# Vision tower, one layer: attention's first tiles placed in early memory, and 15 instead of 14 weight pieces ahead of attention

## The chip, the cores and the metric

The kernel runs on one core of a Trainium2 chip. The metric is the device time of one execution in microseconds; the profile is one further execution, recorded by the hardware profiler. All times below are of the kernel before.

## What is computed

Images of 96 x 96 x 3, 64 of them, are cut into 36 patches each; with a class token that gives 64 x 37 = 2368 tokens of 256 values. The reference is, in short:

```python
h = tokens(x)              # LayerNorm, projection 768 -> 256, LayerNorm, class token, positions
h = h + attention(layernorm(h))
h = h + experts(layernorm(h))

# attention: 16 heads of 16, latent size 128
ct_q  = x @ Wd_q + b;   query = ct_q @ Wu_q + b + rope(ct_q @ Wq_r + b)
ct_kv = x @ Wd_kv + b;  key   = ct_kv @ Wu_k + b + rope(x @ Wk_r + b)
value = ct_kv @ Wu_v + b
out   = softmax(query @ key^T / sqrt(272)) @ value @ Wo + b

# experts: 8, the best 2 of a softmax router for each token, weighted
e(x) = layernorm(x + (gelu(x @ Wi + bi) * sigmoid(x @ Wg + bg)) @ Wo + bo) * gamma + beta
```

All of it is in float32. The expert products run as three products of rounded parts: each expert weight is split into a high part (rounded) and a low part (the rest).

## The kernel before, in words

Each engine has one program written out by hand; semaphores (`need`, `wait_ge`) order them. A wait stops everything behind it on the same engine.

**Tokens** (to about 124 us). 22 groups of three images (111 rows) are taken in 11 pairs. The normalised tokens are turned and lie in `x1T`, one view of the tile `work`. **Weight pieces**: the weights of six experts are split into 36 pieces of 512 KB. Piece q is loaded into `raw_part` (four buffers, L393), ScalarE rounds it into `hi_part` (three buffers, `round_part`, L691), GpSimd subtracts (`lower_part`, L575), and SP stores both parts (L399, L401) and loads piece q + 3. `parts(q)` on SP does these three DMAs. Pieces 0 to 8 are treated with the tokens.

**Projections** (93 to 158 us). Six chunks c: image c mod 3 of each group, first half of the groups (0 to 10) for c < 3, second half for c >= 3. A chunk is 10 units of TensorE, each a bank of 407 columns (L1394, L1399 from x1T; L1406, L1409 from the latents that ScalarE copies in `latents`, L750 and L752). VectorE applies the rotation in `rope_half` (L1000 to L1010), twice a chunk, for keys and queries; GpSimd adds the parts into `turned` (L589, L591), four buffers, in twelve halves m = 0 to 11. SP moves half m into the tiles `keys` and `queries` in another order of partitions (`move_turned`, L436: four DMAs, each 64 partitions of `turned` to 8 partitions). GpSimd may write half m only when move m - 4 has landed. Move 1 and all behind it wait until the last tokens are turned. Pieces 9 to 13 are treated here, by `PROJECT_PARTS`.

**Attention** (160 to 323 us). One loop on each engine, `phase3(s)`, with the stages of different groups side by side. In pass s TensorE does the scores of group s - 1 (L1438, from `q_blocks`, in which ScalarE lays the queries, L777, into a tile that GpSimd zeroed, L596 and L602), turns the probabilities of group s - 2 (L1448), makes the values of group s - 1 (L1466, from `lat_wide`, copied by GpSimd, L611), and so on. The softmax is the row maximum (L1068) and a subtraction (L1071) on VectorE, the exponential on ScalarE (L790), the sum and its inverse (L1082, L1084) on VectorE and the product on GpSimd (L622). VectorE's pass 2, group 1, first waits for all twelve moves (`turned_in`). Pieces 14 to 35 are treated here, one a pass: 22 of them. x2, the normalised result, is written by `norm_rows` (L1056) in three buffers and stored by `store_x2` (L456), eight passes behind. In pass 23 SP first issues the loads of expert 0 (`first_weights_0`, L470 to L476: three of 1 MB, and rows broadcast to 128 partitions), which also wait until all pieces are stored, then the next x2 store and the output rows (L483).

**Routing and experts** (323 us to the end). VectorE picks the experts (L1135 to L1149) and makes the slot tables (L1164 to L1210); TensorE counts (L1518, L1519), completes the split of expert 0's weights in between (L1507, L1508) and builds the table (L1534). Then the expert slots run, 44 of them.

`work` is free for other use once the projections no longer read x1T. Before, `probs`, `pT`, `shifted` and `x2` lie in it, while `lat_wide`, `q_blocks` and `v_blocks` lie where `rot` and `turned` were.

## Time and profile before

| | |
|---|---|
| median of 3 runs | 819.71 us (817.88 to 822.48) |
| the profiled execution | 821.0 us |
| its span | 819.2 us |
| mean granted TensorE clock | 0.958 |
| TensorE / VectorE / ScalarE / GpSimd busy | 747.8 / 564.9 / 456.1 / 401.8 us |
| DMA moved | 153.55 MB, mean 187 GB/s |

"PE" is TensorE, "PEld" its weight loads, "DVE" VectorE, "ACT" ScalarE, "POOL" GpSimd, "SPq" the queue of SyncE, which only issues DMAs. The clock is a share of full speed: 1.00 is 2.4 GHz and 0.50 is 1.2 GHz. "Idle before" is time in which the engine stood before the instruction, with what ended it. A DMA row of SP gives the time that its issue took, not the time to landing.

### The profile page before, as it was taken

The page shows a single profiled execution, that of the slowest core. Times are in us where ns is not written, and L with a number is a line of the kernel's source. Part 1 is how long each engine was busy: PE and PEld are TensorE (multiplying, and loading weights), DVE is VectorE, ACT ScalarE, POOL GpSimd, SP SyncE. Part 2 cuts the span into 40 slices and gives each one's busy share as a digit, 9 for nine tenths or more (in the row PEclk, how much of TensorE's full clock was granted, in tenths as well). Part 3 has the DMA queues.
Part 4 walks back from the last instruction along what each step waited for, and adds up shares of the span by engine and source line. Part 5 has one row for each costly group of instructions (what it writes and reads, how often), then busy time and mean ns, then how long its engine had stood idle before and what let it go on. Part 6 is the DMA issues. An engine that isn't in the chain of part 4 may idle for free.

```text
span 819.2 us, 17050 instructions
## 1 busy us (share of the span) xinstructions
PE 747.8 (91%) x4304; PEld 624.8 (76%) x4305; DVE 564.9 (69%) x1565; ACT 456.1 (56%) x931; POOL 401.8 (49%) x440
## 2 busy tenths in 40 slices
PE   4998789799999998899999999997999999999981
PEld 3776545489889886368888888886888888888871
DVE  1585897557888887867667667774677676667762
ACT  2375532188778774156566555664555566655540
POOL 5133257387665762031455545543455455545533
PEclk9999999979999999779999999999999999999995
DMA  9999726788778778536849217546212125841111
GB/s 298 345 369 387 281 98 206 271 282 285 248 236 257 253 239 301 220 89 258 316 125 378 52 28 283 154 163 242 45 26 32 22 37 179 277 124 28 28 20 14
DMA packets 51069, 153.55 MB, mean 187 GB/s; under 512 B 9700, under 2 KB 25188, under 8 KB 44596
## 3 DMA queue, kind: packets, MB, share of 16 engines
q1 hardware_dynamic: 39156, 125.54, 42.7%
q0 software_dynamic: 8448, 11.72, 8.1%
q10 hardware_dynamic: 3392, 15.47, 5.4%
q8 instruction: 27, 0.44, 0.2%
q14 instruction: 46, 0.38, 0.1%
HBM read 98.99 MB, written 48.71 MB: 180 GB/s over the span
## 4 chain that ended last, share of the span: by engine, by line
PE 68%; DMA 11%; DVE 9%; issue 4%; SPq 3%; POOL 2%; ACT 2%; ACTq 0%; POOLq 0%; DVEq 0%
PE banks L1572 9%; PE banks L1574 9%; PE banks L1573 9%; PE banks L1590 5%; PE banks L1591 5%; PE banks L1592 5%; PE banks L1581 4%; PE banks L1438 3%; PE banks L1466 3%; PE banks L1354 3%; PE banks L1476 3%; DMA raw_part<-expert_weights 3%; DMA up_sb<-weight_hi 2%; DMA up_sb<-expert_rows 2%; PE banks L1485 2%
## 5 line engine op out<-in xcount | busy, mean ns | idle before, releaser
L866 ACT ACTIVATE hid<-banks 128x512 f32<-128x512 f32 x88 | 52.7, 599 | 171.4 <-PE banks L1574 171.4
L1572 PE MATMUL banks<-up_sb,xsT_hi 128*128 x352 | 143.1, 407 | 5.5 <-issue 3.2
L1574 PE MATMUL banks<-up_sb,xsT_lo 128*128 x352 | 138.2, 392 | 0.0
L1573 PE MATMUL banks<-up_sb,xsT_hi 128*128 x352 | 137.7, 391 | 0.0
L1251 DVE SCALAR_TENSOR_TENSOR hid<-gate_sb,hid 128x512 f32<-128x512 f32 x88 | 74.7, 849 | 71.0 <-ACT gate_sb L867 69.6
L575 POOL TENSOR_TENSOR raw_part<-raw_part,hi_part 128x512 fp32r<-128x512 f32 x72 | 90.0, 1270 | 65.3 <-DVE resid L942 46.0
L1590 PE MATMUL banks<-down_sb,hidT_hi 128*128 x352 | 104.6, 297 | 2.7 <-ACT banks L861 2.6
L1591 PE MATMUL banks<-down_sb,hidT_hi 128*128 x352 | 100.8, 286 | 0.0
L1592 PE MATMUL banks<-down_sb,hidT_lo 128*128 x352 | 100.8, 286 | 0.0
L659 POOL TENSOR_TENSOR y_norm<-y_norm,down_sb 128x256 f32<-128x256 f32 x44 | 32.4, 736 | 121.6 <-DVE y_norm L1295 121.6
L667 POOL DMA_INDIRECT out<-y_out,x_token x44 | 70.4, 1599 | 37.3 <-POOL y_out L664 33.4
L1572 PEld LDWEIGHTS banks<-up_sb,xsT_hi 128*128 128x128 f32 x352 | 66.3, 188 | 17.8 <-issue 6.7
L1574 PEld LDWEIGHTS banks<-up_sb,xsT_lo 128*128 128x128 f32 x352 | 66.1, 188 | 14.8
L1573 PEld LDWEIGHTS banks<-up_sb,xsT_hi 128*128 128x128 f32 x352 | 66.5, 189 | 11.2 <-issue 0.2
L1354 PE MATMUL banks<-w_scaled,xT 128*111 128x257 f32 x264 | 62.7, 396 | 9.8 <-DVE z_sb L947 7.8
L1590 PEld LDWEIGHTS banks<-down_sb,hidT_hi 128*128 128x128 f32 x352 | 68.6, 195 | 3.3 <-issue 3.1
L1591 PEld LDWEIGHTS banks<-down_sb,hidT_hi 128*128 128x128 f32 x352 | 68.6, 195 | 0.0
L1592 PEld LDWEIGHTS banks<-down_sb,hidT_lo 128*128 128x128 f32 x352 | 68.5, 195 | 0.0
L1354 PEld LDWEIGHTS banks<-w_scaled,xT 128*111 128x111 f32 x264 | 47.5, 183 | 23.1 <-issue 9.3
L1256 DVE SCALAR_TENSOR_TENSOR hidT_lo<-banks,hidT_hi 128x512 fp32r<-128x512 f32 x88 | 60.0, 681 | 1.7 <-ACT hidT_hi L872 1.7
L854 ACT ACTIVATE banks<-up_sb 128x512 f32 x88 | 55.4, 629 | 4.9 <-issue 4.9
L1581 PE MATMUL banks<-const,hid 128*128 128x128 f32 x352 | 52.7, 272 | 4.6 <-DVE hid L1251 4.6
(215 smaller groups left out, 1698.8 us busy)
## 6 DMA issues: line engine op xcount, KB each, us to landing
raw_part<-expert_weights SPq DMA_DIRECT2D x36, 512.0 KB, 6.1
weight_hi<-hi_part SPq DMA_DIRECT2D x36, 512.0 KB, 5.4
weight_lo<-raw_part SPq DMA_DIRECT2D x36, 512.0 KB, 3.9
up_sb<-weight_hi SPq DMA_DIRECT2D x12, 1024.0 KB, 7.0
up_sb<-weight_lo SPq DMA_DIRECT2D x12, 1024.0 KB, 10.1
up_sb<-expert_rows SPq DMA_DIRECT2D x8, 1024.0 KB, 14.0
x_in<-patch_rows ACTq DMA_DIRECT2D x11, 672.0 KB, 8.7
xT<-patch_cols ACTq DMA_DIRECT2D x11, 666.0 KB, 8.3
```

The lines of the kernel that those rows point to most:

```text
L575: ins = pool.tensor_tensor(part.bitcast(f32r), part, hi_part[:, q % HI_BUFFERS, i * 512:(i + 1) * 512].bitcast(f32), ALU.subtract)
L667: pool.indirect_dma_start(out=out, out_offset=bass.IndirectOffsetOnAxis(ap=x_token[:, buf, :], axis=0), in_=y_out[:, par, :], in_offset=No ...
L1251: v.scalar_tensor_tensor(hid[:, c, :], gate_sb[:, c, :], 1.0, hid[:, c, :], ALU.add, ALU.mult).then_inc(S["hid_ready"], 1)
L1256: v.scalar_tensor_tensor(hidT[1][:, par, 4 * c:4 * c + 4, :], bank[4 + c][:, :].rearrange("p (k n) -> p k n", k=4), 0.5, hidT[0][:, par, 4 ...
L1354: ins = mm(bank[2 * par + i][0:ROWS, 0:ZCOLS], xT[:, s % X_AHEAD, i, k, :], w_scaled[:, k, :], start=(k == 0), stop=(k == 5))
L1572: mm(dst, xsT[0][:, par, k, :], up_weight(e, t, 0, at, 512), start=False, stop=True, skip_group_check=True)
L1573: mm(dst, xsT[0][:, par, k, :], up_weight(e, t, 1, at, 512), start=False, stop=True, skip_group_check=True)
L1574: ins = mm(dst, xsT[1][:, par, k, :], up_weight(e, t, 0, at, 512), start=False, stop=True, skip_group_check=True)
L1581: ins = tr(bank[4 + c][:, k * 128:(k + 1) * 128], hid[:, c, k * 128:(k + 1) * 128], ident)
L1590: mm(y_bank, hidT[0][:, par, k, :], down_weight(e, 0, k * DIM, DIM), start=False, stop=True, skip_group_check=True)
L1591: mm(y_bank, hidT[0][:, par, k, :], down_weight(e, 1, k * DIM, DIM), start=False, stop=True, skip_group_check=True)
L1592: ins = mm(y_bank, hidT[1][:, par, k, :], down_weight(e, 0, k * DIM, DIM), start=False, stop=True, skip_group_check=True)
```

## The change

- **Memory.** x1T is laid out with the two halves of the groups apart, so that its first half is dead after chunk 2. `q_blocks` and `lat_wide` lie in that half, `v_blocks` and one buffer of `shifted` in the other; `probs`, `pT`, the other `shifted` and `x2` take the places behind.
- **Early tiles.** GpSimd zeroes the two q_blocks at halves 6 and 7 and copies the first two lat_wide at halves 8 and 9. ScalarE lays the queries of groups 0 and 1 right after the last latents.
- **Pieces.** Six (9 to 14) are treated with halves 0, 1, 2, 3, 6 and 7; 21 (15 to 35) with attention. SP issues piece 9 ahead of move 0.
- **Banks and waits.** The order of PSUM banks in chunks 3 to 5 is changed, and TensorE starts the scores when the rope has read all but its last eight inputs; it waits for six of these in front of the first values. ScalarE's first exponential and VectorE's pass 2 wait for GpSimd's last zeros.
- **Tables.** One-element activations bring the tables for the square root, the exponential and the GELU in early.
- **Opening.** The mean correction of the projection weights is done in two halves, and TensorE starts after the first.

```diff
@@ -52,8 +52,8 @@
-PROJECT_PARTS = {0: (9,), 1: (10,), 2: (11, 12), 3: (13,), 4: (), 5: ()}
-PARTS_BEFORE = 14
+TURN_PARTS = {0: 9, 2: 10, 3: 11, 4: 12, 6: 13, 7: 14}
+PARTS_BEFORE = 15
@@ -183,23 +184,27 @@
-        probs, pT, shifted = (work[0:ROWS, a:a + 2 * n].rearrange("p (b n) -> p b n", b=2)
-                              for a, n in ((0, WIDE), (2 * WIDE, TRIPLES * ROWS), (2 * WIDE + 2 * TRIPLES * ROWS, HEADS * TOKENS)))
...
+        LAT_AT, HALF_AT = 2 * HEAD_PAIRS * PER_GROUP * TOKENS, 2 * PER_GROUP * CHUNK
+        V_SIZE = 2 * PER_GROUP * WIDE_HEADS * HEAD_DIM
+        q_blocks = work[0:IMAGE_ROWS, 0:LAT_AT].rearrange("p (b h i t) -> p b h i t", b=2, h=HEAD_PAIRS, i=PER_GROUP)
+        lat_wide = work[:, LAT_AT:HALF_AT].rearrange("p (b i c t) -> p b i c t", b=2, i=PER_GROUP, c=PER_GROUP)
+        v_blocks = work[0:ROWS, HALF_AT:HALF_AT + V_SIZE].rearrange("p (b i h d) -> p b i h d", b=2, i=PER_GROUP, h=WIDE_HEADS)
+        shifted_0 = work[0:ROWS, HALF_AT + V_SIZE:HALF_AT + V_SIZE + HEADS * TOKENS]
         top = tb("top", [ROWS, 2, HEADS])
         sums_p = tb("sums_p", [ROWS, 2, HEADS])
         inv_sum = tb("inv_sum", [ROWS, 2, HEADS])
-        lat_wide = tb("lat_wide", [128, 2, PER_GROUP, PER_GROUP, TOKENS])
-        tb("rot_begin", [128, 2 * CHUNK - 2 * PER_GROUP * PER_GROUP * TOKENS - 3 * 2 * HEADS])
-        q_blocks = tb("q_blocks", [IMAGE_ROWS, 2, HEAD_PAIRS, PER_GROUP, TOKENS])
-        v_blocks = tb("v_blocks", [ROWS, 2, PER_GROUP, WIDE_HEADS, HEAD_DIM])
-        tb("turned_begin", [128, 8 * CHUNK + 256 - 2 * HEAD_PAIRS * PER_GROUP * TOKENS - 2 * PER_GROUP * WIDE_HEADS * HEAD_DIM])
+        tb("rot_begin", [128, 2 * CHUNK - 3 * 2 * HEADS])
+        probs = tb("probs", [ROWS, 2, WIDE])
+        pT = tb("pT", [ROWS, 2, TRIPLES * ROWS])
+        shifted_1 = tb("shifted_1", [ROWS, HEADS * TOKENS])
+        shifted = (shifted_0, shifted_1[:, :])
+        tb("turned_begin", [128, 8 * CHUNK + 256 - 2 * WIDE - 2 * TRIPLES * ROWS - HEADS * TOKENS])
         att_a = tb("att_a", [ROWS, WIDE_HEADS * HEAD_DIM])
         att_b = tb("att_b", [ROWS, WIDE_HEADS * HEAD_DIM])
         att = tb("att", [ROWS, 2, WIDE_HEADS * HEAD_DIM])
         attT = tb("attT", [128, 2, 2, ROWS])
         x2T = tb("x2T", [128, 2, 2 * ROWS])
+        x2 = tb("x2", [ROWS, X2_BUFFERS, DIM])
@@ -348,7 +353,7 @@
-            return (6, 7, 2, 3, 0, 1)[n % 6] if n < 3 * UNITS else (4, 5, 6, 7, 2, 3, 0, 1)[(n - 3 * UNITS) % 8]
+            return (6, 7, 2, 3, 0, 1)[n % 6] if n < 3 * UNITS else (4, 5, 2, 3, 6, 7, 0, 1)[(n - 3 * UNITS) % 8]
@@ -404,7 +409,7 @@
-            sp.wait_ge(S["w_ready"], 1)
+            sp.wait_ge(S["w_ready"], 2)
@@ -435,14 +436,15 @@
-            for c in range(CHUNKS):
-                mine = PROJECT_PARTS[c]
-                move_turned(2 * c)
-                for q in mine[:1]:
-                    parts(q)
-                move_turned(2 * c + 1)
-                for q in mine[1:]:
-                    parts(q)
+            sp.wait_ge(S["keys_zeroed"], 1)
+            for m in range(2 * CHUNKS):
+                if m == 1:
+                    sp.wait_ge(S["x1T_ready"], PAIRS)
+                if m == 0:
+                    parts(TURN_PARTS[m])
+                move_turned(m)
+                if m > 0 and m in TURN_PARTS:
+                    parts(TURN_PARTS[m])
@@ -589,27 +590,34 @@
-                    for n in mine[q:q + 1]:
-                        lower_part(n)
-                    if m == 2 * CHUNKS - 2:
-                        need_first(pool, "turned_c", 2 * m + 2)
-                        pool.memset(q_blocks[:, 0, :, :, :], 0.0).then_inc(S["attn_zero"], 1)
+                    if m in TURN_PARTS:
+                        lower_part(TURN_PARTS[m])
+                    if m in (2 * PER_GROUP, 2 * PER_GROUP + 1):
+                        need_first(pool, "rope_ps", 8 * PER_GROUP)
+                        pool.memset(q_blocks[:, m % 2, :, :, :], 0.0).then_inc(S["attn_zero"], 1)
+
+                    if m in (2 * PER_GROUP + 2, 2 * PER_GROUP + 3):
+                        widen_latents(m % 2)
+
+            def widen_latents(g):
+                need(pool, "attn_zero", min(g + 1, 2))
+                need(pool, "lat_ready", 2 * PER_GROUP if g < HALF_GROUPS else 2 * CHUNKS)
+                need(pool, "v_ps", g - 1)
+                pool.tensor_copy(lat_wide[:, g % 2, :, :, :], latT[:, :, g * TOKENS:(g + 1) * TOKENS].unsqueeze(2).broadcast_to(
+                    [128, PER_GROUP, PER_GROUP, TOKENS])).then_inc(S["wide_c"], 1)
 
             for c in range(CHUNKS):
                 phase2(c)
 
             pool.wait_ge(S["turned_c"], 4 * CHUNKS)
-            pool.memset(q_blocks[:, 1, :, :, :], 0.0).then_inc(S["attn_zero"], 1)
             pool.wait_ge(S["rope_ps"], 8 * CHUNKS)
             pool.memset(probs[:, :, HEADS * TOKENS:], 0.0).then_inc(S["attn_zero"], 1)
             pool.memset(v_blocks[:, :, :, HEADS:, :], 0.0).then_inc(S["attn_zero"], 1)
             pool.wait_ge(S["bias_ready"], 1)
 
             def phase3(s):
-                if live(s):
-                    need(pool, "v_ps", s - 1)
-                    pool.tensor_copy(lat_wide[:, s % 2, :, :, :], latT[:, :, s * TOKENS:(s + 1) * TOKENS].unsqueeze(2).broadcast_to(
-                        [128, PER_GROUP, PER_GROUP, TOKENS])).then_inc(S["wide_c"], 1)
+                if live(s) and s >= 2:
+                    widen_latents(s)
@@ -717,8 +725,13 @@
-                    A(x1T[:, :, p * 2 * TOKENS:(p + 1) * 2 * TOKENS], bank[4 + p % 2][:, 0:4 * ROWS].rearrange("p (k n) -> p k n", k=2 * PER_GROUP), ACT.Copy
-                      ).then_inc(S["x1T_ready"], 1)
+                    turned_x1 = bank[4 + p % 2][:, 0:4 * ROWS].rearrange("p (k n) -> p k n", k=2 * PER_GROUP)
+                    half, at = divmod(2 * p * TOKENS, CHUNK)
+                    first = min(2 * TOKENS, CHUNK - at)
+                    ins = A(x1T[:, half, :, at:at + first], turned_x1[:, :, 0:first], ACT.Copy)
+                    if first < 2 * TOKENS:
+                        ins = A(x1T[:, half + 1, :, 0:2 * TOKENS - first], turned_x1[:, :, first:], ACT.Copy)
+                    ins.then_inc(S["x1T_ready"], 1)
@@ -733,8 +746,9 @@
+            act.wait_ge(S["colb_loaded"], 16)
+            A(table_end[0:1, 0:1], colb[0:1, 0:1], ACT.Sqrt, scale=0.0)
             act.wait_ge(S["wproj_loaded"], 32)
-            act.wait_ge(S["colb_loaded"], 16)
@@ -754,12 +768,26 @@
+            def lay_queries(g):
+                turned_in(act, g // HALF_GROUPS)
+                need(act, "attn_zero", min(g + 1, 2))
+                need(act, "scores_ps", g - 1)
+                for i in range(PER_GROUP):
+                    here = slice(i * PAIR_ROWS, (i + 1) * PAIR_ROWS)
+                    ins = A(q_blocks[here, g % 2, :, i, :], queries[here, :, g * TOKENS:(g + 1) * TOKENS], ACT.Copy)
+                ins.then_inc(S["queries_ready"], 1)
+
             for c in range(CHUNKS):
                 latents(c)
                 if c < 3:
                     phase1(PAIRS + 1 + c)
-                for q in PROJECT_PARTS[c]:
-                    round_part(q)
+                if c == 3:
+                    A(table_end[0:1, 0:1], colb[0:1, 0:1], ACT.Exp, scale=0.0)
+                for m in (2 * c, 2 * c + 1):
+                    if m in TURN_PARTS:
+                        round_part(TURN_PARTS[m])
+            lay_queries(0)
+            lay_queries(1)
@@ -785,9 +806,10 @@
+                    need(act, "attn_zero", 4)
                     need(act, "less_c", g + 1)
                     need(act, "pT_ps", 2 * (g - 1))
-                    A(probs[:, g % 2, 0:HEADS * TOKENS], shifted[:, g % 2, :], ACT.Exp, scale=SCORE_SCALE).then_inc(S["exp_c"], 1)
+                    A(probs[:, g % 2, 0:HEADS * TOKENS], shifted[g % 2], ACT.Exp, scale=SCORE_SCALE).then_inc(S["exp_c"], 1)
@@ -827,6 +849,7 @@
+            A(table_end[0:1, 4:5], table_end[0:1, 0:1], ACT.Gelu)
@@ -971,8 +994,9 @@
-            v.scalar_tensor_tensor(w_scaled[:, :, 0:DIM], bank[6][:, 0:DIM].unsqueeze(1).broadcast_to([128, 6, DIM]), -1.0 / PATCH_DIM, w_scaled[:, :, 0:DIM],
-                                   ALU.mult, ALU.add).then_inc(S["w_ready"], 1)
+            for k in (0, 3):
+                v.scalar_tensor_tensor(w_scaled[:, k:k + 3, 0:DIM], bank[6][:, 0:DIM].unsqueeze(1).broadcast_to([128, 3, DIM]), -1.0 / PATCH_DIM,
+                                       w_scaled[:, k:k + 3, 0:DIM], ALU.mult, ALU.add).then_inc(S["w_ready"], 1)
@@ -1107,6 +1131,7 @@
+                    v.wait_ge(S["attn_zero"], 4)
@@ -1351,6 +1375,8 @@
+                        if s == 0 and i == 0 and k in (0, 3):
+                            pe.wait_ge(S["w_ready"], k // 3 + 1)
@@ -1386,7 +1411,7 @@
-                x = [x1T[:, PER_GROUP * k + image, half * CHUNK:(half + 1) * CHUNK] for k in range(2)]
+                x = [x1T[:, half, PER_GROUP * k + image, :] for k in range(2)]
@@ -1416,7 +1441,7 @@
-            pe.wait_ge(S["rope_c"], 12 * CHUNKS)
+            pe.wait_ge(S["rope_c"], 12 * CHUNKS - 8)
@@ -1458,6 +1483,7 @@
+                    need(pe, "rope_c", 12 * CHUNKS - 2)
                     need(pe, "v_ready", g)
                     need(pe, "attT_ready", g - 2)
                     need(pe, "wide_c", g + 1)

```

## Rows read from the trace of the kernel before

**Rows 1.** The page's part 2: the span in 40 slices of 20.5 us.
```profile
PE   4998789799999998899999999997999999999981
...
PEclk9999999979999999779999999999999999999995
```

**Rows 2.** Stretches (us): engines' busy us (count), TensorE's clock, DMA share, GB/s.
```profile
156.50:160.40 3.90, 0.02 (x2) 0.04 (x1) 1.53 (x3) 1.49 (x4) 2.13 (x3) 1.00 0.68 260
158.00:168.00 10.00, 5.80 (x22) 5.03 (x23) 1.58 (x3) 5.65 (x9) 6.74 (x11) 0.62 0.52 184
160.60:174.00 13.40, 11.60 (x49) 10.21 (x50) 4.12 (x6) 8.51 (x16) 11.56 (x15) 0.50 0.65 223
```

**Rows 3.** The chain that ended last: start us, us, what.
```profile
165.43 2.90 PE banks L1466 x6
...
176.05 1.53 PE banks L1438 x16
177.58 0.62 PE banks L1448 x6
...
182.02 1.53 PE banks L1438 x16
```

**Rows 4.** SP's queue in order of time: start us, us, line, DMA.
```profile
124.33 2.60 SPq L436 DMA_DIRECT2D queries<-turned  x4
...
129.60 0.46 SPq L399 DMA_DIRECT2D weight_hi<-hi_part  x1
...
130.58 1.43 SPq L393 DMA_DIRECT2D raw_part<-expert_weights  x1
132.05 3.55 SPq L436 DMA_DIRECT2D queries<-turned  x4
...
166.30 2.58 SPq L436 DMA_DIRECT2D queries<-turned  x4
```

**Rows 5.** VectorE and GpSimd, 156 to 177: start us, us, instruction [idle before].
```profile
157.40 0.63 DVE L1010 SCALAR_TENSOR_TENSOR rot<-banks,colb,rot 128x407 f32<-128x407 f32 x1
...
161.94 0.91 POOL L589 TENSOR_TENSOR turned<-rot 128x407 f32<-128x407 f32 x1 [3.20 <-DMA queries<-turned]
...
172.11 0.78 DVE L1068 TENSOR_REDUCE top<-banks 111x16 f32<-111x592 f32 x1 [2.91 <-DMA queries<-turned]
...
175.66 1.18 POOL L622 TENSOR_TENSOR work<-work,inv_sum 111x592 f32<-111x592 f32 x1 [1.60 <-DVE inv_sum L1084]
```

**Rows 6.** SP's queue and VectorE at the end of attention.
```profile
307.26 0.39 SPq L399 DMA_DIRECT2D weight_hi<-hi_part  x1
...
310.36 0.34 SPq L401 DMA_DIRECT2D weight_lo<-raw_part  x1
...
310.75 1.26 SPq L456 DMA_DIRECT2D x_rows<-work  x2
...
314.83 0.37 SPq L470 DMA_DIRECT2D up_sb<-expert_weights  x1
...
317.53 0.97 SPq L456 DMA_DIRECT2D x_rows<-work  x2
...
329.88 0.41 DVE L1056 TENSOR_SCALAR work<-resid,mv,rs_all 111x256 f32<-111x256 f32 x1 [4.23 <-DMA x_rows<-work]
```

**Rows 7.** Stretches as in rows 2, behind attention.
```profile
331.80:335.60 3.80, 0.04 (x2) 0.03 (x1) 3.49 (x12) 1.25 (x2) 0.00 (x0) 0.85 0.00 0
335.60:341.20 5.60, 5.60 (x12) 3.24 (x13) 5.20 (x16) 0.00 (x0) 1.50 (x3) 0.50 0.47 134
```

**Rows 8.** VectorE's one-hot rows and TensorE's slot tables.
```profile
346.43 1.89 DVE L1196 TENSOR_TENSOR at_row<-const,small 111x512 fp32r<-111x512 f32 x3
...
351.42 7.97 PE L1534 MATMUL banks<-slot_tokens,at_row 111*128 111x44 f32 x44
```

**Rows 9.** Stretches as in rows 2: the token phase.
```profile
10.00:74.00 64.00, 60.10 (x268) 47.19 (x268) 40.01 (x169) 33.85 (x68) 17.04 (x13) 0.97 1.03 359
```

**Rows 10.** VectorE in the opening.
```profile
17.25 1.76 DVE L974 SCALAR_TENSOR_TENSOR w_scaled<-banks,w_scaled 128x1536 f32<-128x1536 f32 x1 [16.14 <-PE banks L1344]
```

24 lines of the change are left out of this document (5 added, 19 removed).

## The prediction, made before the changed kernel was run

> **What bounds the kernel now.** The page's slices come first [rows 1]: each digit is 20.5 us. TensorE's is 9 nearly everywhere behind the first six; it is thin in the eighth (143 to 164 us) and in the 16th and 17th (307 to 348), and the granted clock falls in the ninth (164 to 184) and in the 17th and 18th (328 to 369). The change works at these two places, so I read two seams: where attention starts, and where it hands over to the routing. Between and behind them TensorE is full and nothing is edited.
>
> At the **first seam** TensorE ends the projections at 156.5, stands still for 3.9 us, and then works at half clock, 1.2 GHz, from 160.6 to 174.0 [rows 2]. The chain [rows 3] shows it reach the third pass of the attention loop (scores of group 2) at 176.05, turn group 1's probabilities at 177.58, and begin the fourth pass at 182.02. From 176.05 it is at full clock.
>
> What feeds that start is SP's queue [rows 4]. From 124.33, when the last tile of turned tokens lets it pass, to 166.30 + 2.58 = 168.88 it issues without a pause: 11 moves of turned halves (four DMAs each, 2.6 us where nothing is in the way) and four weight pieces (10 to 13; three DMAs of 512 KB each). So the moves land late, GpSimd waits 3.2 us for a buffer of `turned` at 161.94, and VectorE's softmax of group 1 waits for the last move until 172.11 [rows 5]. From that point the softmax takes to 175.66 + 1.18 = 176.84, 4.73 us; TensorE needs it at 177.58, so there is 0.7 us of slack today.
>
> At the **second seam** SP issues the last piece's low half at 310.36, then eight small stores, and only at 314.83 the first 1 MB expert load; the x2 store behind those loads goes out at 317.53 and lands 11.7 us later. VectorE stands for 4.23 us until 329.88, because it wants that x2 buffer back [rows 6]. TensorE waits 3.8 us for the routing behind it, its clock drops in that gap, and 5.6 us of work run at half clock before it recovers [rows 7].
>
> **The change part by part.**
>
> *The early tiles (q_blocks, lat_wide in the dead half of x1T).* Two memsets, two copies and six ScalarE fills leave the stretch behind 156.5 for the time when TensorE is still projecting. The 3.9 us gap and the 1.8 us one at 165.43 [rows 2, 3] can go. But this alone moves nothing: pass three needs group 1's softmax, and VectorE still waits there for all twelve moves. TensorE would only finish passes one and two sooner and wait longer in front of pass three. What counts is when the last move lands.
>
> *The moves and the pieces.* Piece 14 is now treated before attention, so between 124.3 and the last move SP has 11 moves and five pieces instead of four. Nothing leaves that queue. What a piece costs there: 44.55 us less 11 x 2.60 is 15.95 us for four pieces, 4.0 us each. The rows of piece 10 agree: 2.45 us of issuing (129.60 to 132.05), and the next move takes 3.55 instead of 2.60 [rows 4]. Lower end 1.4 us, its three issues with nothing in the way; upper end 4.4 us, 1.57 MB at the 359 GB/s of the window in which DMA is saturated [rows 9]. I take 4.0, the mean over this very queue: the last move lands at 176.1, group 1's probabilities are ready at 180.8, and TensorE turns them then instead of at 177.58: **+3.2 us** at the fourth pass (from 0.7 at the lower end to 3.7 at the upper). The scores of group 2 fit in front of it even at half clock (twice 1.53 us, [rows 3]) from 177.7 on.
>
> The moves draw half of the DMA engines' time at 184 GB/s [rows 2]. The Trainium skill, DMA: Bandwidth & Descriptors, section "Why a DMA increments its semaphore by 16 and not by 1", says that a DMA from SP uses the largest number of engines up to 16 that divides both outer dimensions, the lowest-numbered ones; a move writes 8 partitions, so it would sit on 8 engines that every piece also needs. By that rule nothing overlaps, a piece costs its full 4.4 us, and the sum below would be 0.4 us worse; the share of 0.52 agrees.
>
> *Piece 14's rounding on ScalarE* stands in front of the fifth chunk's latents. Its load is issued behind move 2 and piece 11, near 136; if it lands as late as the last move does (5.8 us from its first issue, 166.30 to 172.11), that is near 142, about when TensorE wants those latents. A delay of 1 or 2 us there is covered by the late moves: 0, and 2 if they are not late.
>
> *One piece fewer in attention.* GpSimd's last lowering falls one group earlier, so SP is free at 307.26 instead of at 310.75. Its eight stores and the first expert load follow 4.08 us later as before (310.75 to 314.83), at 311.3: 3.5 us earlier. The x2 store then lands at 326.3; VectorE, which arrives at 325.66, waits 0.65 instead of 4.23 us. The routing moves by 3.5 us and TensorE's gap of 3.8 us shrinks to 0.3. Without the gap I expect no drop of the clock, so that the 5.6 us at half clock cost 2.8. Together **-6.3 us** (-3.5 if the clock falls all the same; 0 if the loads are held by something else). The next work, TensorE's slot tables at 351.4, then waits for nothing: VectorE's one-hot rows in front of them (from 346.43) move by 3.5 to 342.9, and TensorE comes to them at 345.1 [rows 8].
>
> *The opening.* Halving the 1.76 us weight correction [rows 10] lets TensorE start its token products 0.9 us earlier. But from 10 to 74 the DMA share is 1.03 [rows 9], the bytes stay the same, so 0; at best -1. The three table loads are moved from places where ScalarE is ahead of its inputs to others: 0; the one for the exponential lies in front of the wait for the moves. Bank order, TensorE's looser waits on the rope steps and the split copy of x1T: 0, under the same cover. Added waits: ScalarE's exponential of group 0 now waits for GpSimd's last two memsets, and behind it queue the v_blocks copies and piece 16; VectorE's softmax of group 1 waits for them too. Both are set when GpSimd has turned the last half, which is before the last move can even be issued, so they can't end last: 0. GpSimd turns its last halves as moves 4 to 7 land; each of these now has one piece more ahead of it, yet all are issued before the last four moves, and that queue, not GpSimd, stays the bound.
>
> **Sum.** +3.2 - 6.3 = -3.1 us. The profiled execution took 821.0 (span 819.2), 1.3 above the median of 819.71; so 817.9 there, and **816.6** against the median. I count 0.5% (4.1 us) as what a measurement of this kernel can tell from nothing: below 815.6 is faster, above 823.8 slower.
>
> **The rivals.**
> *A. The pieces fit in.* If the earlier piece order lets DMA work in its pauses and the last move lands no later than 172.1, the fourth pass comes 0.7 us sooner and the sum is -7.0: 812.7. For it: the queue is not full all the time (share 0.52 from 158 to 168). Against: SP itself had no pause in 44 us. The far bound is a last move that waits only for the rope's end at 158.0 [rows 5]: 1.8 for the turn, 5.8 from first issue to landing (166.30 to 172.11), 165.6; that is 6.5 us earlier than today and 0.7 of slack, -13.5 in all, 806.2.
> *B. The clock drops at the second seam all the same*, since thin matmuls of the routing stand there: only 3.5 comes back, -0.3 in all, 819.4.
> *C. Slower: the clock at the first seam.* TensorE now does its first scores at 157 and then waits for GpSimd and again for the last move, two gaps of 5 us or more. If the half clock lasts beyond 180.8, each pass of 6 us (182.02 - 176.05) costs 6 more. Two passes at half clock, less the scores that are covered, add 10.6: 827.2. It decides from about 7 us of extra half clock on. Against: in the trace the full clock came back 8.6 us after TensorE stood last (165.4 to 174.0).
> *D. Nothing at the second seam*, as another wait holds the loads: +3.2, 822.9.
>
> **How the numbers follow.** Forecast 0.45, A 0.2, B 0.15, C 0.12, D 0.08. The forecast's own spread (its piece at 1.4 or 4.4 us) puts about 0.4 of its cases below 815.6. Faster: 0.18 + 0.19 + 0.03 = 0.40. Slower: C and a part of D, 0.16. Same: the rest, 0.44. The range takes A without its far bound, B, D and the forecast with its spread: 809.5 to 824.0.
>
> **What would show it.** Right: q_blocks' scores start within 1 us of the last projection; the last move's issue ends near 173 and VectorE's wait before the second row maximum ends near 176; the fourth pass starts 3 us later than 182; at the second seam SP issues the first expert load right behind eight stores with no wait for a piece in front of them, VectorE's 4.2 us wait for the x2 store is below 1, and the clock there shows no half between the routing's matmuls and the slot tables. Wrong: a last landing before 172 (A), half clock in the fourth pass (C), or VectorE still waiting 4 us for the x2 store (D).

## The result, and the profile after

The changed kernel took 815.89 us in the median of 14 runs (814.22 to 823.20), the kernel before 822.33 (816.17 to 828.23) beside it. The ratio is 0.9935, with a 95% interval of 0.9908 to 0.9962: 5.3 us faster (the two medians alone differ by 6.4). In a second comparison (below, in another group of runs) the ratio of the same two kernels was 0.9980 (0.9954 to 1.0005), 1.6 us. The two intervals overlap only between 0.9954 and 0.9962; the mean of both is 3.5 us faster, the forecast was 3.1.

The profiled execution of the changed kernel is its slowest one: 823.20 us, span 821.4, against 821.0 and 819.2 before. So the spans can't be set against each other, and the stages must be. The cut into stages: SP's first move of query halves (the last tokens are turned), TensorE's fourth pass, its last group's scores, the slot tables, the end. All are starts in the engines' own lists; the kernel before has its fourth pass at 181.85 there and its last scores at 307.22.

| stage (us) | before | after |
|---|---|---|
| start to first query move | 124.33 | 128.82 |
| **first seam**: to fourth pass | 57.52 | 62.95 |
| attention: to last group's scores | 125.37 | 126.54 |
| **second seam**: to slot tables | 44.20 | 37.41 |
| slot tables to the end | 467.78 | 465.68 |

The first row is not the change's: the same changed kernel, profiled again, comes there at 122.84, and over all 13 other profiled executions of this document it lies between 119.96 and 126.3. The two seams are the change's: +5.4 and -6.8.

**First seam.** The page's part 2 of the changed kernel, TensorE and its clock, in slices of 20.5 us (against [rows 1]):

```profile
PE   4998789879999999899999999997999999999981
PEclk9998989978999999989999999999999999999995
```

The eighth slice has filled up (7 to 8), the ninth, 164 to 185 us, has emptied (9 to 7), and the clock is below full in the ninth and now in the tenth too. Behind attention the long dip of before (7 7) is a single 8. Stretches of the changed kernel (columns: length, then busy us and count of TensorE, its weight load, VectorE, ScalarE, GpSimd, then clock, DMA share, GB/s; against [rows 2, 7]):

```profile
172.00:182.00 10.00, 6.12 (x25) 5.22 (x26) 1.55 (x2) 3.00 (x7) 5.88 (x6) 0.66 0.71 240
182.00:192.00 10.00, 9.31 (x49) 8.24 (x50) 5.74 (x11) 7.86 (x17) 7.01 (x9) 0.66 0.93 340
...
336.00:342.00 6.00, 5.40 (x8) 2.06 (x8) 5.43 (x20) 2.31 (x3) 0.00 (x0) 0.72 0.07 19
342.00:348.00 6.00, 5.51 (x18) 2.92 (x19) 5.34 (x18) 2.67 (x5) 1.51 (x3) 1.00 0.45 115
```

In the first of them TensorE stands for 3.9 of 10 us, and through both the granted clock is 0.66, a mix of its two levels, 1.2 and 2.4 GHz. SP's queue of the changed kernel in order of time (start, length; against [rows 4]), with piece 14 as the three rows from 161.72:

```profile
128.82 2.58 SPq L437 DMA_DIRECT2D queries<-turned  x4
...
161.72 0.44 SPq L404 DMA_DIRECT2D weight_hi<-hi_part  x1
162.21 0.64 SPq L406 DMA_DIRECT2D weight_lo<-raw_part  x1
162.90 1.87 SPq L398 DMA_DIRECT2D raw_part<-expert_weights  x1
164.81 3.58 SPq L437 DMA_DIRECT2D keys<-turned  x4
...
174.10 2.58 SPq L437 DMA_DIRECT2D queries<-turned  x4
```

From first to last query move are 45.28 us, where they were 41.97. TensorE in the changed kernel:

```profile
166.56 1.69 PE L1463 MATMUL banks<-keys,work 96*111 96x74 f32 x16
168.09 1.49 PE L1492 MATMUL banks<-wvo_sb,work 128*111 128x256 f32 x6
170.01 1.75 PE L1463 MATMUL banks<-keys,work 96*111 96x74 f32 x16 [0.44 <-DMA keys<-turned]
174.40 1.46 PE L1473 MATMUL banks<-const,probs 111*111 111x111 f32 x6 [2.64 <-POOL probs L630]
175.66 2.77 PE L1492 MATMUL banks<-wvo_sb,work 128*111 128x256 f32 x6
178.22 2.22 PE L1502 MATMUL banks<-work,pT 111*111 111x144 f32 x12
181.92 2.42 PE L1463 MATMUL banks<-keys,work 96*111 96x74 f32 x16 [1.48 <-DVE shifted L1095]
185.03 1.46 PE L1473 MATMUL banks<-const,probs 111*111 111x111 f32 x6 [0.69 <-POOL probs L630]
...
186.65 2.77 PE L1492 MATMUL banks<-wvo_sb,work 128*111 128x256 f32 x6
...
191.77 1.69 PE L1463 MATMUL banks<-keys,work 96*111 96x74 f32 x16
```

The early tiles do what they say: the first scores follow the projections (166.56) without a pause, where TensorE had stood 3.9 us. Then it waits, twice, and its clock falls: the values' six products (L1492) take 1.49 us at 168.09 and 2.77 at 175.66. The clock is up again for a short time and falls a second time in the third pass: granted were 0.51 from 172.5 to 179.4, 1.00 from 179.4 to 182.8 (with the 1.48 us of standing in it) and 0.50 from 182.8 to 189.6. The third pass begins at 181.92 because VectorE, in the changed kernel, got no further:

```profile
180.19 0.78 DVE L1092 TENSOR_REDUCE top<-banks 111x16 f32<-111x592 f32 x1 [8.29 <-DMA queries<-turned]
```

It waited 8.29 us for the last move, not 2.91 [rows 5].

**Second seam.** SP's queue of the changed kernel (against [rows 6]):

```profile
314.03 0.34 SPq L406 DMA_DIRECT2D weight_lo<-raw_part  x1
...
320.27 0.37 SPq L472 DMA_DIRECT2D up_sb<-expert_weights  x1
...
323.01 0.98 SPq L458 DMA_DIRECT2D x_rows<-x  x2
```

and VectorE's row that had waited 4.23 us for that last kind of store:

```profile
336.80 0.41 DVE L1080 TENSOR_SCALAR x<-resid,mv,rs_all 111x256 f32<-111x256 f32 x1
```

It has no wait. Counted from the last group's scores (307.22 and 318.31) the store goes out at 4.7 us instead of 10.3. TensorE reaches the routing with its clock full, as its first two products there show, before and after:

```profile
335.57 0.90 PE L1518 MATMUL banks<-lg,const 111*111 111x168 f32 x2 [3.76 <-DVE lg L1149]
```

```profile
342.49 0.54 PE L1544 MATMUL banks<-lg,const 111*111 111x168 f32 x2 [0.74 <-DVE lg L1174]
```

The 0.72 from 336 to 342 lies ahead of them: the expert's weights, which TensorE splits there, run at half clock from 336.35 until shortly before 340, and the clock is at 1.00 from 340 on.

### The profile page after: what moved, and what is told of

Read it like the earlier page. It is cut to its first block, busy times and chain, and to the rows that moved or that the text cites. A ratio compares the mean times of both kernels' runs of the same rounds, so it can differ in the third digit from the quotient of the medians.

```text
span 821.4 us, 17099 instructions
## 1 busy us (share of the span) xinstructions
PE 748.7 (91%) x4304; PEld 625.1 (76%) x4305; DVE 564.2 (69%) x1566; ACT 454.6 (55%) x934; POOL 403.9 (49%) x440
## 4 chain that ended last, share of the span: by engine, by line
PE 67%; DMA 12%; DVE 11%; issue 4%; SPq 3%; ACT 2%; POOL 1%; ACTq 0%; DVEq 0%; POOLq 0%
PE banks L1598 9%; PE banks L1600 8%; PE banks L1599 8%; PE banks L1616 5%; PE banks L1617 5%; PE banks L1618 5%; PE banks L1607 4%; DMA weight_lo<-raw_part 4%; PE banks L1463 3%; PE banks L1492 3%; PE banks L1502 3%; DMA raw_part<-expert_weights 3%; DMA up_sb<-weight_hi 2%; PE banks L1380 2%; DMA up_sb<-expert_rows 2%
## 5 line engine op out<-in xcount | busy, mean ns | idle before, releaser
L1599 PEld LDWEIGHTS banks<-up_sb,xsT_hi 128*128 128x128 f32 x352 | 66.4, 189 | 10.7
L654 POOL DMA_INDIRECT xs<-x_rows,x_token x40 | 43.4, 1085 | 30.7 <-POOL x_token L652 26.9
## 6 DMA issues: line engine op xcount, KB each, us to landing
x_in<-patch_rows ACTq DMA_DIRECT2D x11, 672.0 KB, 10.3
```

The costliest lines, as they stand in the source:

```text
L1599: mm(dst, xsT[0][:, par, k, :], up_weight(e, t, 1, at, 512), start=False, stop=True, skip_group_check=True)
```

## The experiments

All ratios are to the kernel before in the same group of runs. In the table, times at the first seam count from the first query move's issue; "resumes" is VectorE past its wait for the last move, "third" and "fourth" are TensorE's passes; second seam and wait (VectorE's longest for an x2 store) as above.

| kernel | ratio (95%) | last move | resumes | third | fourth | second seam | wait |
|---|---|---|---|---|---|---|---|
| before | | 41.97 | 47.78 | 51.56 | 57.52 | 44.20 | 4.23 |
| changed | 0.9935 (0.9908 to 0.9962) | 45.28 | 51.37 | 53.10 | 62.95 | 37.41 | 0 |
| changed, again | 0.9980 (0.9954 to 1.0005) | 44.38 | 50.26 | 51.99 | 62.37 | 37.39 | 0 |
| changed, piece 14 back | 0.9975 (0.9947 to 1.0003) | 40.43 | 46.73 | 48.45 | 56.07 | 44.58 | 4.78 |
| before, new places | 0.9971 (0.9947 to 0.9995) | 44.74 | 50.20 | 51.93 | 59.47 | 41.34 | 2.30 |
| before, store first | 0.9915 (0.9879 to 0.9950) | 41.63 | 47.69 | 50.51 | 56.96 | 37.54 | 0.36 |
| piece 14 back, store first | 0.9873 (0.9833 to 0.9913) | 40.58 | 46.39 | 48.54 | 55.73 | 37.40 | 0.33 |
| changed, store first | 0.9936 (0.9903 to 0.9968) | 44.20 | 50.69 | 52.42 | 62.05 | 37.40 | 0 |
| changed, late tiles | 0.9958 (0.9935 to 0.9980) | 44.73 | 50.54 | 54.25 | 60.23 | 37.63 | 0.19 |
| changed, old opening | 0.9938 (0.9909 to 0.9966) | 45.99 | 52.34 | 54.07 | 61.68 | 37.66 | 0.30 |
| 23 pieces, store first | 0.9892 (0.9856 to 0.9927) | 36.75 | 42.37 | 46.28 | 52.26 | 40.93 | 3.21 |
| 24 pieces, store first | 0.9934 (0.9906 to 0.9963) | 35.14 | 40.21 | 46.17 | 52.15 | 43.74 | 3.07 |
| 22 pieces, store first, no early tables | 0.9872 (0.9831 to 0.9913) | 40.02 | 45.73 | 48.31 | 55.08 | 37.55 | 0.35 |
| changed, store first, SP's pieces 13 and 14 last | 0.9993 (0.9966 to 1.0019) | 40.14 | 45.41 | 57.05 | 65.62 | 37.40 | 0 |

"22 pieces" are those treated with attention (piece 14 back), "23" and "24" leave piece 13, and then piece 12, to attention too.

The columns of the first seam fit together. Where the probabilities of group 1 are what TensorE waits for in the third pass, it turns them 4.8 us after VectorE resumes (4.78 to 4.84). From there to the fourth pass it needs 4.4 to 4.5 us at full clock, and 6.5 to 7.3 in three profiles, whose clock in that stretch is 0.61 to 0.68: the changed kernel, the same again, and the same with the store first. So the fourth pass begins 14.7 to 15.7 us behind the issue of the last move in every run with full clock there, and 17.7 to 18.0 behind it in those three. Only two runs fall out, and in both something else comes last: 24 pieces (17.0) and the last row (25.5).

### The changed kernel again, and piece 14 back in attention

> The changed kernel as it is, as the reference of this group. Both theories: 0.990 to 0.997 of the kernel before (its first comparison gave 0.9935). If the late token phase of the changed kernel's first profile (x1T ready 4.5 us later than before) belongs to the change, the issue of the first move stands near 128.8 us again; if it was that execution's own, it stands near 124.3 us.

0.9980 (0.9954 to 1.0005). First move's issue 122.84: the late token phase was that execution's own. The seams repeat within 0.6 us.

```diff
-TURN_PARTS = {0: 9, 2: 10, 3: 11, 4: 12, 6: 13, 7: 14}
-PARTS_BEFORE = 15
+TURN_PARTS = {0: 9, 2: 10, 3: 11, 4: 12, 6: 13}
+PARTS_BEFORE = 14
```

> The changed kernel with its fourteenth piece (number 14) back in attention, all else kept. Theory P (the gain is the shorter SyncE queue at the end of attention): the first seam wins back 3.4 to 5.4 us (first move's issue to fourth pass near 58 us instead of 63), the second seam loses 6 to 7 us (last group's scores to slot tables near 44.6 us instead of 37.8), so 1 to 3 us slower than the changed kernel, 0.995 to 0.998 of the kernel before. Rival R (the gain comes from the early tiles, the opening and the tables, and the schedule nets nothing or costs): as fast as the changed kernel or up to 3 us faster, 0.990 to 0.9935.

VectorE in this version, at both seams:

```profile
171.47 0.77 DVE L1092 TENSOR_REDUCE top<-banks 111x16 f32<-111x592 f32 x1 [6.51 <-DMA queries<-turned]
...
327.29 0.41 DVE L1080 TENSOR_SCALAR x<-resid,mv,rs_all 111x256 f32<-111x256 f32 x1 [4.78 <-DMA x_rows<-x]
```

One piece is worth 6.3 to 6.9 us at the first seam (56.07 against 62.37 and 62.95) and 7.2 at the second (44.58 against 37.4), with opposite signs. So the piece as such brings next to nothing. Of theory P the second seam came as expected (44.58 for 44.6), the first gave more back than its 3.4 to 5.4 us, its net gain of 1 to 3 us for the piece did not show, and the run as a whole was as fast as the changed kernel (0.9975 and 0.9980). What this version has on the kernel before at the first seam, 56.07 against 57.52, lies ahead of the last move's issue (40.43 against 41.97, with the same eleven moves and four pieces); behind it both need the same, 15.64 and 15.55 us. Whether the pieces' new places among the moves shorten the queue or another part of the change does, no run here separates.

### The new places alone, in the kernel before

```diff
-PROJECT_PARTS = {0: (9,), 1: (10,), 2: (11, 12), 3: (13,), 4: (), 5: ()}
-PARTS_BEFORE = 14
+TURN_PARTS = {0: 9, 2: 10, 3: 11, 4: 12, 6: 13, 7: 14}
+PARTS_BEFORE = 15
```

> The kernel before with only the new places of the weight pieces (six with the turned halves, 21 with attention); the layout of the working memory, the late tiles, the opening and the tables stay. Theory P: the second seam shrinks by 6 to 7 us as in the changed kernel, the first grows by 3 to 5: 1 to 3 us faster than before, 0.996 to 0.999. Rival R: no faster than before, 1.000 to 1.004. If the early tiles matter at the first seam, the first seam is longer here than the 63 us of the changed kernel (first move's issue to fourth pass).

0.9971, inside theory P's range, but neither stage came as it had said: the first seam grew by 2.0 us (3 to 5 expected) and the second shrank by 2.9 (6 to 7 expected). That the time fits all the same is in part luck. The first seam is 59.47, *shorter* than the changed kernel's 62.4 to 63, though SP's queue is as long (44.74); its third pass is at full clock. The early tiles cost something here; the run with late tiles below takes that up. At the second seam the store goes out 7.4 us behind the last scores, not 4.7, and 2.30 us of VectorE's wait are left:

```profile
329.26 0.41 DVE L1054 TENSOR_SCALAR work<-resid,mv,rs_all 111x256 f32<-111x256 f32 x1 [2.30 <-DMA x_rows<-work]
```

TensorE stood 3.02 us there, and 3.5 us of the work behind ran at half clock. So the piece alone, in the kernel before, brings 2.9 of the 6.8 us that the changed kernel shows at this seam. What brings the rest is not shown; late tiles or the old opening in the changed kernel keep it (37.63 and 37.66).

### The store ahead of the first expert loads, in the kernel before

```diff
     parts(PARTS_BEFORE + s)
-    if s == GROUPS + 1:
-        first_weights_0()
     if live(s - NORM_LAG - 1) and s - NORM_LAG - 1 < GROUPS - X2_LATE:
         store_x2(s - NORM_LAG - 1)
+    if s == GROUPS + 1:
+        first_weights_0()
```

> The kernel before, with only this changed: in the pass in which SyncE issues the first expert weights, it issues the store of a finished group's rows ahead of them, not behind. Theory W (the 4.2 us that VectorE waits at the second seam are the late store that frees its buffer, and they set the end): VectorE's wait falls to under 1 us, the second seam shrinks by 3 to 4 us and by 2.8 more if TensorE's clock doesn't fall: 0.992 to 0.996 with nothing paid at the first seam. Rival V (the expert weights' own landing or TensorE sets the seam, not that store): the wait falls but the slot tables come at the same time, 0.999 to 1.002.

0.9915 (0.9879 to 0.9950), and the seam 6.7 us shorter, as theory W had it. Rival V fell. SP's queue of this version,

```profile
315.48 0.85 SPq L456 DMA_DIRECT2D x_rows<-work  x2
316.44 0.36 SPq L470 DMA_DIRECT2D up_sb<-expert_weights  x1
```

then VectorE, which in the kernel before stood 4.23 us at this row,

```profile
326.40 0.41 DVE L1056 TENSOR_SCALAR work<-resid,mv,rs_all 111x256 f32<-111x256 f32 x1
```

and TensorE:

```profile
332.34 0.45 PE L1518 MATMUL banks<-lg,const 111*111 111x168 f32 x2
...
345.48 0.70 PE L1534 MATMUL banks<-slot_tokens,at_row 111*128 111x44 f32 x2
```

The expert load goes out at 316.44, *later* than before (314.83), and the seam is still 37.54 instead of 44.20. The load was never late. The store was: behind the loads it took 12.3 us to land (317.53 to 329.8), and VectorE wants its buffer. Ahead of them its last part has landed by 317.4, 1.9 us after it went out. The neighbours in the kernel before say the same: the store issued at 312.97, just ahead of the loads, landed in 1.5 to 1.7 us, those issued at 319.45 and 321.31, behind them, in 9.0 to 10.7. This edit moves no piece and gives 0.85%, more than the whole change in the same group of runs (0.9980).

### Store first, in the changed kernel with 22 and with 21 pieces in attention

> The changed kernel with piece 14 back in attention and the finished group's store ahead of the first expert loads. Theory W (the second seam is VectorE's wait for that store, whatever the number of pieces): first seam near 56 us as in the run with piece 14 alone, last group's scores to slot tables 37.5 us instead of 44.6: 7 us faster than that run, 8 us (0.990) faster than the kernel before, the fastest so far. Rival Q (SyncE's shorter queue gives something besides the wait): the second seam stays above 40 us and the time above 0.993.

0.9873, second seam 37.40, first 55.73: theory W in both seams, and faster than its 0.990. With the same version without the early tables (below) it is the fastest of all (median 811.14 us against 821.09).

> The changed kernel with only the store put ahead of the first expert loads. Theory W: the wait is down to under 1 us in the changed kernel already, so the second seam stays near 37.4 us and the time is that of the changed kernel within 1 us, 0.994 to 0.998; piece 14 ahead of attention then buys nothing and costs its 6 us at the first seam. Rival Q: the second seam shrinks below 36 us, and this one beats the version with piece 14 back in attention.

Second seam 37.40, as without the edit. 0.9936, 0.0063 above the version with piece 14 back, 5.2 us, where the first seam says 6.3. (The ends of the two intervals overlap, 0.9903 and 0.9913; the seams decide.) With the store first, piece 14 ahead of attention is a pure loss, and rival Q fell in both runs.

### Late tiles, in the changed kernel

```diff
-            if m in (2 * PER_GROUP, 2 * PER_GROUP + 1):
-                ... memset(q_blocks[:, m % 2, ...])
-            if m in (2 * PER_GROUP + 2, 2 * PER_GROUP + 3):
-                widen_latents(m % 2)
+            if m == 2 * CHUNKS - 2:
+                ... memset(q_blocks[:, 0, ...])
...
-            lay_queries(0)
-            lay_queries(1)
```

with the second zeroing behind the last turned half, and `widen_latents(s)` and `lay_queries(s)` in each pass of attention.

> The changed kernel with the query blocks zeroed, the latents widened and the queries laid at the places of the kernel before; six pieces, layout, opening and tables stay. Theory K (early tiles send TensorE into its first two passes early, it then stands for the last move and does the third pass at half clock, which costs 2.8 us): first move's issue to fourth pass falls from 62.4 to near 59.5 us, as in the kernel before with only the new places of the pieces; about 3 us faster than the changed kernel, 0.993 to 0.996. Rival J (the early tiles save about 1.4 us at this seam, as 57.5 against 56.1 us with five pieces suggests): the seam is 63 to 64 us, 1 us slower than the changed kernel.

TensorE of this version, first the stretch ahead of the third pass and then the scores of the third and fourth, and TensorE of the changed kernel profiled again:

```profile
164.40:177.20 12.80, 12.76 (x62) 11.65 (x63) 5.14 (x8) 9.09 (x19) 10.67 (x15) 0.60 0.69 229
177.23 1.69 PE L1459 MATMUL banks<-keys,work 96*111 96x74 f32 x16
...
183.21 1.69 PE L1459 MATMUL banks<-keys,work 96*111 96x74 f32 x16
```

```profile
169.85 1.71 PE L1502 MATMUL banks<-work,pT 111*111 111x144 f32 x12
174.83 3.23 PE L1463 MATMUL banks<-keys,work 96*111 96x74 f32 x16 [3.27 <-DVE shifted L1095]
177.94 1.46 PE L1473 MATMUL banks<-const,probs 111*111 111x111 f32 x6
...
182.12 2.39 PE L1502 MATMUL banks<-work,pT 111*111 111x144 f32 x12
...
185.21 1.69 PE L1463 MATMUL banks<-keys,work 96*111 96x74 f32 x16
```

The seam fell to 60.23 (expected 59.5), 1.5 to 2.7 us shorter than in the four profiles with early tiles and 15 pieces (61.68 to 62.95, the last row of the table left out), so theory K and not J. The last move goes out, and VectorE resumes, at nearly the same time as in the changed kernel profiled again (44.73 and 44.38; 50.54 and 50.26), so the difference lies behind. With late tiles the third pass starts 2 us later (54.25 against 52.0) but takes 5.98 us at full clock, with early ones 10.38, most of it at half. TensorE worked on without a gap from 164.4 to 177.2 in the one, at a mean clock of 0.60, and was back at full clock for the pass. In the other the clock had come back too, for the last product of the second pass (1.71 us at 169.85, where full clock takes 1.65; 0.94 granted from 169.8 to 171.5). Then TensorE stood 3.27 us, the clock fell again (0.79 from 171.5 to 174.8), and the pass ran at 0.50 until 183.

The second fall doesn't come every time. In the run with the old opening (next), which has the early tiles as well, TensorE stood 1.06 us in front of the third pass and 1.35 in it, and the pass was at full clock (7.61 us with that wait). That seam is 61.68 because the last move went out late (45.99), 15.69 us ahead of the fourth pass. So early tiles cost 2.0 to 2.8 us where the clock falls again, in three of these four profiles, and nothing where it does not. The whole time doesn't settle it: 0.9958 lies within the intervals of both measurements of the changed kernel.

### The opening

```diff
-            for k in (0, 3):
-                v.scalar_tensor_tensor(w_scaled[:, k:k + 3, 0:DIM], ...)
+            v.scalar_tensor_tensor(w_scaled[:, :, 0:DIM], ...)
```

with TensorE waiting for it ahead of the first token products, and no early load of the square root's table.

> The changed kernel with the opening of the kernel before: the embedding weights corrected in one instruction, TensorE waiting for all of them, no table load ahead. Recorded estimate: worth 0 to 1 us, so the same time as the changed kernel within 1 us. Rival O (the opening is worth 2 to 3 us, since TensorE's clock fell to half from 20 us to 24 us in the kernel before and not in the changed one): issue of the first move 2 to 3 us later than the changed kernel's 122.8 and 128.8 us, and the time 2 to 3 us above the changed kernel's. The spread of that issue between executions of one kernel, 6 us, may hide either.

0.9938 beside the changed kernel's 0.9935 and 0.9980; first query move at 126.3, inside the spread of the others. Nothing to be told, as the estimate had it. The half clock from 20 to 24 us, for which rival O had been made (0.57 granted there in the kernel before), isn't there in this execution either: 1.00.

### More pieces in attention, and the tables

> As the version with the store first and piece 14 back in attention, with piece 13 in attention too (four pieces with the turned halves, 23 with attention). Theory S (at the first seam the moves go out back to back on SyncE's queue, so each piece there costs its 4 us and the moves bind): first move's issue to fourth pass 55.7 less 4, near 52 us; with the store first the second seam keeps 37.5 us: 3 to 4 us faster than with 22 pieces, 0.982 to 0.985. Rival T (with 14 pieces the projections or GpSimd bind already, or the 23rd piece brings VectorE's wait back, since SyncE's store stands behind the last lowering): first seam above 54 us or second above 40 us, 0.987 or more.

The first seam gave 3.5 us more (52.26): theory S. The second took them back:

```profile
331.83 0.41 DVE L1080 TENSOR_SCALAR x<-resid,mv,rs_all 111x256 f32<-111x256 f32 x1 [3.21 <-DMA x_rows<-x]
```

It is not the store that was put first. That one goes out at 316.17, and VectorE passes its row at 322.98 with no wait. It is the next group's, still behind the loads:

```profile
316.17 0.85 SPq L458 DMA_DIRECT2D x_rows<-x  x2
317.13 0.36 SPq L472 DMA_DIRECT2D up_sb<-expert_weights  x1
...
320.87 0.87 SPq L458 DMA_DIRECT2D x_rows<-x  x2
```

In SP's queue the loads stand behind the stores of the last piece, which now comes a pass later; they go out 13.6 us behind the last scores, where 22 pieces have 8.5, and the store behind them is late by as much. The seam is 40.93. Rival T had that number (second seam above 40, 0.987 or more), but with another mechanism, the first store held by the last lowering. In sum 0.9892, not told apart from 22 pieces. Both stores ahead of the loads was not tried.

> The same with three pieces with the turned halves and 24 with attention. The last piece's lowering now falls in the same pass in which the store that VectorE wants is issued. Theory S: first seam near 48 to 50 us, but the store stands behind that lowering, VectorE waits 2 to 5 us again and the second seam is 40 to 44 us: no faster than with 23 pieces, 0.982 to 0.988. Rival U (that store is early enough even there): second seam near 37.5 us and 0.978 to 0.981.

Neither in whole: moving piece 12 as well no longer shortens the first seam (52.15 after 52.26, 48 to 50 expected), although the last move goes out 1.6 us sooner. VectorE resumes 2.2 us sooner, but the third pass comes at the same point (46.17, 46.28). TensorE is the later one now: from 161.49 to 167.74 it runs the second pass's last products at half clock without a pause and goes straight into the third, which is at full clock. The second seam is 43.74 with a wait of 3.07 us, as theory S had it. 0.9934, slower than the 0.982 to 0.988 of theory S.

And the early tables taken out, from the version with 22 pieces and the store first:

```diff
-                if c == 3:
-                    A(table_end[0:1, 0:1], colb[0:1, 0:1], ACT.Exp, scale=0.0)
...
-            A(table_end[0:1, 4:5], table_end[0:1, 0:1], ACT.Gelu)
```

> The version with the store first and piece 14 back in attention, without the two table loads asked for ahead (Exp before the last projections, Gelu after the routing's exponential). Recorded estimate: they are worth nothing; slot tables to the end stays at 466.7 within 1 us, the time at 0.987 within 0.003. Rival G (the Gelu table lay on the path before the first expert): slot tables to the end near 468 us, as in the kernel before, and 1.3 us slower.

0.9872 (0.9831 to 0.9913) and 467.51 us behind the slot tables, against 0.9873 and 466.75: the time is the same, so the tables are worth nothing that can be seen, as the recorded estimate had it. The 0.8 us in one stage of one profile tells nothing, since that stage spreads from 465.7 to 468.2 over the profiles.

### SP's commands of pieces 13 and 14 behind the last move

```diff
-                if m > 0 and m in TURN_PARTS:
+                if m > 0 and m in TURN_PARTS and TURN_PARTS[m] < 13:
                     parts(TURN_PARTS[m])
+            parts(13)
+            parts(14)
```

> The changed kernel with the store first, and with SyncE's commands for pieces 13 and 14 issued behind the last move of turned halves; GpSimd and ScalarE work on the two pieces where the changed kernel does. Theory S (only SyncE's queue makes a piece dear at the first seam): the last move is issued 36 to 37 us after the first one instead of 44.4, the fourth pass comes 8 us earlier, near 54 us, unless the later loads of pieces 15 to 17 hold ScalarE; 0.983 to 0.987. Rival E (the rounding and lowering of the pieces on ScalarE and GpSimd cost as much as the queue): the fourth pass stays at 58 us or later.

0.9993 (0.9966 to 1.0019), first seam 65.62: a miss for theory S. The last move went out 40.14 us behind the first, not 36 to 37, because the projections themselves ended late (first scores at 37.1 us behind the first query move, 32.1 with piece 14 back). With 24 pieces, too, the last move goes out 3.1 us behind the first scores: that is the end of what a shorter queue can give. And then ScalarE stood in front of a piece:

```profile
176.94 1.06 ACT L701 ACTIVATE hi_part<-raw_part 128x1024 fp32r<-128x1024 f32 x1 [8.60 <-DMA raw_part<-expert_weights]
```

Its load was issued only behind the moves. The copy of the turned probabilities (pT), which TensorE needs, waits behind it on ScalarE. So the place of a piece on SP can't be chosen apart from its place on ScalarE; whether GpSimd's and ScalarE's work on a piece costs by itself (rival E) stays open, since this run has both the late load and the work.

## Why the prediction was right, step by step

The likeliest case was 816.6 us, 3.1 faster. Measured: 5.3 and 1.6 faster. Within 0.5% and faster had nearly the same chance, and the two comparisons fell on either side of that line. One of the two large terms was 2 us too small and the other held; that the mean, 3.5, lies so near 3.1 is in part luck, as the sum by stages at the end shows.

- **Piece 14 at the first seam, +3.2: mis-sized.** The step's own part held. The queue from first to last query move is 44.2 to 46.0 us with the piece and 40.0 to 40.6 without it (44.74 against 41.63 and 41.97 in the layout of before): 2.8 to 6.0 for one piece, where 4.0 was taken. By the rule that the prediction cites from the Trainium skill, DMA: Bandwidth & Descriptors, section "Why a DMA increments its semaphore by 16 and not by 1", a piece would have cost its full 4.4, the prediction's upper estimate; the measured values lie on both sides of that, so they decide nothing. VectorE resumes at 50.3 to 52.3 instead of 45.7 to 46.7. TensorE turns group 1's probabilities 2.8 us later than before (55.61 behind the first query move in the mean of three profiles of the changed kernel, its store first or not, against 52.78 of the two of before); 3.2 were forecast. But the fourth pass comes 6.3 to 6.9 us later with the piece than without, and 5.2 later than before (62.46 against 57.24). The other 2.4 us are half clock behind that point, 6.84 us to the fourth pass instead of 4.46: the weak form of rival C. It had asked for two whole passes at half clock; one, in part, is what came, and the fourth pass is at full clock in every run. That TensorE's wait for the last move grows by the very time that the early tiles save was in the prediction ("wait longer in front of pass three"); that the wait would cost clock in the forecast case as well was not.
- **The early tiles alone, 0: right while the clock holds.** Counted from the last move's issue to the fourth pass, early and late tiles need the same at full clock: 15.1 to 15.7 us early, 14.7 to 15.6 late. Where the clock falls again behind the earlier start they cost 2.0 to 2.8. That happened in three of the four profiles named above, and with 22 pieces in attention in none of three.
- **Piece 14's rounding, 0: bigger than thought, mostly covered.** ScalarE waited for the loads of pieces 13 and 14 at the two rows below, and TensorE stood 3.70 us behind the latents that queue there, where 1 or 2 had been named. The first scores came at 37.7 and 35.6 us behind the first query move (32.1 without piece 14). But the last move goes out only at 44.2 to 46.0, where 3.1 us behind those scores would have been possible, so little or none of this is on the path.

ScalarE in the changed kernel, then TensorE:

```profile
142.01 1.06 ACT L699 ACTIVATE hi_part<-raw_part 128x1024 fp32r<-128x1024 f32 x1 [4.79 <-DMA raw_part<-expert_weights]
148.99 1.06 ACT L699 ACTIVATE hi_part<-raw_part 128x1024 fp32r<-128x1024 f32 x1 [5.92 <-DMA raw_part<-expert_weights]
```

```profile
151.08 2.12 PE L1431 MATMUL banks<-latT,wk_sb 128*128 128x407 f32 x4 [3.70 <-ACT latT L766]
153.00 4.14 PE L1434 MATMUL banks<-ctq,wq_sb 128*128 128x407 f32 x8
```

- **One piece fewer in attention, -6.3: right in the changed kernel.** Measured -6.8, and +7.2 when the piece went back. The chain was the one named: an earlier store (by 5.6 us against the last scores, not 3.5), VectorE's wait gone, TensorE's gap down from 3.76 to 0.74, no half clock in the routing. In the kernel before, the piece alone gave only -2.9 in its one profile; whether the term needs some other part of the change as well stays open, and the prediction did not ask. (The 11.7 us that it gives from the store's issue to landing count from the second of the store's two DMAs; from 317.53 they are 12.3.) What the prediction had not seen either is that the piece was only one way to the store. It priced the expert loads and the store as one block that moves together; the run with the store first shows that the store alone is worth all of it.
- **Opening, tables, -1 to 0: right**, as far as the spread lets it be told.
- **Rivals.** A fell: VectorE got past the last move 2.5 to 4.6 us later than in the kernel before, not sooner. B fell: from the routing's first products to the slot tables the clock is full. D fell: SP's loads go out 5.6 us earlier against the last scores, and the wait is gone. C holds in its weak form.
- **Sum by stages**: +5.2 - 6.8 = -1.6. From slot tables to the end, the changed kernel shows 465.7, 466.2 and 467.3 where the two of before show 467.8 and 467.7: 1.4 us that no run here ties to a part of the change, since the kernel before with only new places shows 466.4 as well. Token phase and attention between the seams spread by 9 and 6 us over the executions, more than the whole effect. That spread may be the reason for the two ratios; it was not pinned down. Another was not excluded: the group with 0.9980 ran on chip 5, the later ones on chip 3, where the changed kernel's near relatives (store first, late tiles, old opening) stand at 0.9936 to 0.9958.

## What to carry to other kernels

When a buffer's release is a DMA, look at what stands ahead of it in its queue: here two small stores behind 1 MB loads cost 6.7 us of 820, and swapping the order of two lines recovered them with no other edit. Price a moved piece of work at both ends and ask which single instruction there sets the price; if one end is a wait that can be taken away directly, do that, and the piece can stay where it is cheap. Then look at the next store in the queue: with one more piece in attention it was the next group's that held VectorE for 3.21 us. Earlier work for an engine that then waits anyway can cost: the wait gets longer, and TensorE came out of it at half clock in three profiles of four, for 2.0 to 2.8 us. And read both stages of an expectation, not only the time: with the new places alone the time fitted and both stages were off.

## What the hardware showed that was not expected

- At the first seam 12.8 us of work without a gap, at a mean clock of 0.60, came out ahead of an earlier start with 2.65 and 3.27 us of standing in it: 60.23 against 62.37 us to the fourth pass, with the last move issued at nearly the same time (44.73 and 44.38). The clock, back at full after the first stand, fell again at the second.
- A store of 111 rows took 12.3 us to land behind three 1 MB loads [rows 6], and 1.9 us ahead of them, in the kernel before with the store first (out at 315.48, its last part landed by 317.4).
- The same program up to there (the changed kernel twice, and with the store first) issues its first query move at 119.96, 122.84 and 128.82 us, 9 us apart, behind a token phase in which DMA is saturated (share 1.03 in [rows 9]).
